# Loads of up to eight cells instead of four in a two-layer graph kernel on eight cores

## The diff under test

The constant that cuts a row, a column or the repeated loads into loads goes from 4 to 8.

```diff
 CELL = STEP_T * W
-GROUP = 4
+GROUP = 8
 BASE = 89
 SLOTS = BASE + (STEPS - 2) // STEP_T
```

## The program it belongs to

```python
def _L0_gnn_ref(input, adj, weight, bias):
    a = adj + jnp.eye(n, dtype=adj.dtype)
    d = jax.lax.rsqrt(jnp.sum(a, axis=1))
    adj_norm = d[:, None] * a * d[None, :]
    return adj_norm @ (input @ weight) + bias

def _L1_gnn_ref(z, dist_matrix, W, B):
    msg = z @ W + B
    sens = jnp.exp(-(1.0 / r - 1.0 / mu) ** 2 / (2.0 * sigma * sigma))   # r = dist_matrix, mu 1, sigma 0.5
    weights = jnp.where(dist_matrix < 1.0, sens, 0.0)
    return weights @ msg

h = jnp.maximum(_layernorm(x), 0.0)
x = x + _L0_gnn_ref(h, adj, L0_gnn_weight, L0_gnn_bias)
h = jnp.maximum(_layernorm(x), 0.0)
x = x + _L1_gnn_ref(h, adj, L1_gnn_W, L1_gnn_B)
```

## The kernel as it stood

| | |
|---|---|
| median of 2 runs | 361.41 us (360.41 to 362.42) |
| the profiled execution's own time | 360.47 us |
| span of its slowest core | 358.9 us |
| TensorE busy | 318.6 us (89%) |
| VectorE busy | 250.1 us (70%) |
| ScalarE busy | 153.3 us (43%) |
| HBM read | 79.95 MB |
| issues of `adj_cells` | 38 of 1024 KB, 10 of 768 KB, 14 of 512 KB, 46 of 256 KB |

### One profiled run, no edit

One profiled execution on the slowest core, in us unless ns is written; L12 is line 12 of the kernel. 1 busy time (PEld: TensorE's weight loads), 2 busy tenths in 40 slices (PEclk: granted clock), 3 DMA queues, 4 the chain that ended last, 5 costly groups with the idle time before them and its releaser, 6 DMA issues.

```text
span 358.9 us, 4664 instructions; the slowest of 8 cores (354.9 to 358.9 us)
## 1 busy us (share of the span) xinstructions
PE 318.6 (89%) x1132; PEld 192.2 (54%) x1132; DVE 250.1 (70%) x430; ACT 153.3 (43%) x352; POOL 2.8 (1%) x20
## 2 busy tenths in 40 slices
PE   4994792995969799999999899999998899899996
PEld 2874440553636555646464656567663566566662
DVE  0189848868696877747998999887702887884440
ACT  3333130030303033030318917999839548849500
POOL 3000000000000000000000000000000000000000
PEclk9998598798989899999999999999999999999999
DMA  7999999999999999899997927346999111100000
GB/s 171 323 319 331 326 335 336 329 331 330 329 335 330 291 258 293 289 306 295 311 338 181 317 76 273 139 154 184 279 325 351 37 57 29 32 0 1 2 0 30
DMA packets 20522, 80.52 MB, mean 224 GB/s; under 512 B 2192, under 2 KB 2704, under 8 KB 14864
## 3 DMA queue, kind: packets, MB, share of 16 engines
q1 hardware_dynamic: 19488, 79.18, 68.5%
q10 hardware_dynamic: 1008, 1.05, 1.4%
HBM read 79.95 MB, written 0.26 MB: 223 GB/s over the span
## 4 chain that ended last, share of the span: by engine, by line
PE 44%; DMA 25%; DVE 17%; issue 7%; ACT 4%; SPq 1%; DVEq 1%; ACTq 0%
DMA store<-adj_cells 24%; PE bank L550 15%; PE bank L555 11%; PE bank L630 6%; DVE row_part L851 4%; PE bank L569 4%; DVE store L907 2%; PE bank L487 2%; DVE store L946 2%; DVE row_part L861 2%; PE bank L620 1%; PE bank L502 1%; PE bank L495 1%; DMA store<-x_turned 1%; DVE store L942 1%
## 5 line engine op out<-in xcount | busy, mean ns | idle before, releaser
L550 PE MATMUL bank<-store,support 128*128 128x512 f32 x300 | 142.1, 614 | 11.6 <-DMA store<-adj_cells 9.8
L550 PEld LDWEIGHTS bank<-store,support 128*128 128x128 f32 x300 | 57.9, 198 | 73.3 <-issue 72.0
L555 PE MATMUL bank<-store,support 128*128 128x256 f32 x296 | 73.7, 400 | 11.1 <-DMA store<-adj_cells 5.9
L555 PEld LDWEIGHTS bank<-store,support 128*128 128x128 f32 x296 | 58.3, 199 | 28.7 <-issue 21.4
L851 DVE TENSOR_TENSOR row_part<-row_part,store 128x1024 f32<-128x1024 f32 x40 | 49.0, 1225 | 16.3 <-DMA store<-adj_cells 13.3
L680 ACT ACTIVATE degree<-bank 128x2 f32<-128x2 f32 (+1 forms) x15 | 2.5, 168 | 132.2 <-PE bank L532 127.0
L569 PE MATMUL bank<-store,support 128*128 128x512 f32 x64 | 28.9, 594 | 2.1 <-ACT support L706 1.5
L630 PE MATMUL bank<-store 128*128 128x512 f32 x64 | 28.5, 593 | 0.0
L913 DVE TENSOR_TENSOR store<-store 128x1024 f32<-128x1024 f32 x16 | 19.3, 1221 | 7.7 <-ACT store L722 7.6
L900 DVE TENSOR_TENSOR store<-store 128x256 f32<-128x256 f32 (+3 forms) x28 | 22.0, 787 | 2.9
L929 DVE TENSOR_TENSOR own_sum<-own_sum,store 128x512 f32<-128x512 f32 x30 | 20.7, 691 | 4.6 <-DMA store<-adj_own 2.2
(11 more groups left out here) (94 smaller groups left out, 287.9 us busy)
## 6 DMA issues: line engine op xcount, KB each, us to landing
store<-adj_cells SPq DMA_DIRECT2D x38, 1024.0 KB, 14.9
store<-adj_cells SPq DMA_DIRECT2D x46, 256.0 KB, 10.4
store<-adj_own SPq DMA_DIRECT2D x8, 1024.0 KB, 7.0
store<-adj_cells SPq DMA_DIRECT2D x10, 768.0 KB, 12.1
store<-adj_cells SPq DMA_DIRECT2D x14, 512.0 KB, 10.8
store<-x_turned SPq DMA_DIRECT2D x8, 256.0 KB, 6.7
store<-x_tiles SPq DMA_DIRECT2D x5, 256.0 KB, 2.7
store<-x_tiles ACTq DMA_DIRECT2D x3, 256.0 KB, 12.0
```

The source lines that it names most:

```text
L550: last = pe.matmul(bank[j][:, :].rearrange("p (h w) -> p h w", w=W), support[:, k, 0:D], cut, start=first, stop=False, skip_group_check=True)
L555: last = pe.matmul(bank[j][:, half], support[:, k, 0:D], store[:, slot, a, :], start=first and n == 0, stop=False, skip_group_check=True)
```

## On the chip

The kernel now needs 1.1% more time.

The changed kernel takes 365.71 us (median of 11 runs) beside 361.73 us for the kernel before on the same chip: 1.011 of its time, 95% interval 1.0077 to 1.0142. The loss is small but real.

A forecast was written before the change was run, and what follows sets the result against it. Transfers were to bound 30 to 120 us, VectorE's row sums the stretch between, TensorE 150 to 265 us. Sum: 361.4 - 1.5 + 3.2 + 2 + 1 = 366 us, range 358 to 379 us.

The forecast's parts named there:

- the three smaller ones: Fewer single sums and fixed costs on VectorE -1.5 us, loads waiting for eight slots +2 us, final repeated loads +1 us.
- The forecast's main term, +3.2 us for the grain of the waits: TensorE's waits on loads: four more cells, 1 MB, land 3.2 us later; only the last stall before saturation carries through: +3.2 us.
- the bytes stay as they are: From 30 to 120 us transfers limit at 325 to 335 GB/s; with unchanged bytes, longer loads can't shorten that.
- The wait for eight slots, +2 us: A load finding no slots at once waits for eight, where DMA share is already 0.98 and 0.90: estimated +2 us.
- a delay is carried to the end from where TensorE saturates, near 150 us: Only the last of TensorE's load waits (9.8 and 5.9 us) that stalls before saturation reaches the end: +3.2 us.
- The order of the last repeated loads: At the final repeated loads, eight cells of one column go before the other; 6.4 us more ahead, mostly hidden: +1 us.
- TensorE's products: From 150 to 265 us TensorE is busy 113 of 115 us, and its products were claimed not to change.
- The saving on VectorE by fewer single-cell sums, -1.5 us: VectorE row sums: half of 20 singles pair up, about 1 us, plus fewer fixed costs in column sums: -1.5 us.

The follow-up runs named there:

- the first comparison: The changed kernel (constant 8 instead of 4) against the kernel before on the same chip: 365.71 us beside 361.73 us, ratio 1.011.

## Afterwards

### Why the time came out at 366 us, and not for the reason given

The forecast was 366 us and the kernel takes 365.71 us (1.011 of the time before). That the sum came out is in part luck: its largest term was put down to the wrong cause, and the three smaller ones can't be found in the time. Below, the n-th degree's sum is TensorE's small product for the n-th row of cells, a mark of how far the work has come.

- **The main cause** is that the eleven loads of eight cells, eight of them of rows, each travel as one issue of 2 MB. Issued as two transfers of 1 MB under one signal, with the same slots, the same waits for all eight cells and the same sums, the kernel takes 1.0026 of the time before (1.0005 to 1.0047) instead of 1.011 (1.0077 to 1.0142): some three quarters of the loss are gone. The two ratios are from different chips, each with the kernel before beside it. Two comparisons on one chip each agree. With the eleven loads laid out in memory as two halves of 8 KB packets but still issued once, the kernel took 361.42 us, and with 8 KB packets too but every load of more than four cells issued in two, 360.15 us (358.39 us before). With only the column loads put back to four cells it took 1.0102 of the time before, and with only the row loads 1.0035. A third comparison is too uncertain to add to this: the changed kernel itself, repeated beside the 360.15 us, took 361.31 us, but the four lower of its six runs have a median of 360.69 us.
- **The forecast's main term, +3.2 us for the grain of the waits, failed as the cause it named.** It held that what waits for a load's first cell starts 3.2 us later, whatever the transfer, and took eight cells for the usual size of a load, where only eleven of 80 loads came to it. With transfers, waits and sums all put back to four cells the kernel takes 1.0047 of the time before (1.0012 to 1.0082), no better than with the transfers alone halved (1.0032 on the same chip, 0.9992 to 1.0072). The waits are there: the products that wait for the second column's first load began at 67.3 us with eight cells, instead of 61.4 us with four (slowest core of each). With columns alone put back to four cells the sixth degree's sum came at 121.8 us instead of 124.4 us, but the time was still 1.0102 of that before. The early start was lost again before the fourteenth degree.
- **The step beneath it that failed was to put the transfers themselves at no cost**, since "the bytes stay as they are". The rate did stay (330 against 335 GB/s from 30 to 60 us). But the same bytes in one issue instead of two cost most of the loss. In the traces a load also lands later: its 16 parts came 3.3 us apart instead of 1.6 us, and the same 59 cells were complete at 60.3 us instead of 58.2 us, as a load counts from its last part. The Trainium skill, in "DMA: Bandwidth & Descriptors", section "Why a DMA increments its semaphore by 16 and not by 1", says that the engines of one transfer finish independently and that only the full 16 means that all has landed. The trace agrees, with the 16 parts of one load of the changed kernel landing from 45.1 to 49.0 us (medians over cores). This late landing isn't shown to be the cost: with 8 KB packets in one issue the 59 cells were complete at 58.5 us, as with two issues, and the kernel was slow all the same.
- **The wait for eight slots, +2 us, is not seen in the time.** It was expected from 120 to 200 us, where a load that finds no free slots would wait for eight of them. From 120 to 150 us the transfers' share rose (from 0.98 to 0.99, on another chip from 0.92 to 0.95), and from 150 to 200 us it fell a little (0.90 to 0.86, and 0.89 to 0.87). A gap came at 75 to 85 us, where a column's eight cells go over those of the column before and were issued at 78.3 us instead of 70.8 us: 3.8 us without transfers on the slowest core, 2.7 us as a median over cores. It looks like the loss and isn't: with the columns alone put back to four cells the gap is 0.1 us, and the kernel takes 1.0102 of the time before; with the rows alone it is 1.8 us, and the kernel takes 1.0035.
- **That a delay is carried to the end from where TensorE saturates, near 150 us, fits the traces.** In the two kernels of the first comparison the third degree's sum is 5.2 us late, the sixth 5.1 us, the fourteenth, near 245 us, 4.9 us. On a second chip it is 5.3, 3.7 and 2.9 us. From 150 to 265 us TensorE of the changed kernel was busy 115 of 115 us there.
- **The order of the last repeated loads, eight cells of one column before the other, +1 us, can't be made out.** From the fourteenth degree's sum to the end of the traced execution it is 117.7 us before and 119.2 us after on the first chip, 118.8 us and 117.3 us on the second.
- **TensorE's products did change**, though the forecast held that they don't: 252 of 512 columns instead of 300, and 392 of 256 columns instead of 296. It cost no time that shows: in the kernel before, four wide ones took 1.72 us at 202.7 us, and the eight narrow ones behind them 1.73 us.
- **The saving on VectorE by fewer single-cell sums, -1.5 us, is in its busy time (250.1 to 248.2 us) and not in the run's.** Where the loads come late, VectorE waits for them: 23.7 us for cells ahead of its row sums, instead of 19.9 us.
- **The late start hides.** The first products come at 44.3 us instead of 36.8 us (medians over cores), since their scale stands behind the sums of eight cells. With each load of more than four cells issued in two the start was still at 42.8 us and most of the loss gone; with one issue and 8 KB packets it was at 43.0 us and the loss stayed.

What stays open: some 0.3 to 0.5% is left in every kernel that keeps the changed order and slots, with a lower bound of the interval close to zero; which of the two it is wasn't tried. And it isn't settled by what the 2 MB issue costs. Laid out so that its packets are of 8 KB, the parts of a load land as close together as before (1.6 us), and still the kernel takes 1.0091 (1.0067 to 1.0115). So the spread of the parts is a companion of the cost and not shown to be any of it. The traces are one execution each: from the fourteenth degree's sum to the end they differ by up to 4.2 us (116.6 us with every larger load issued in two, 120.8 us with every row and column load put back to four cells), about the size of the whole loss.

### What to carry to other kernels

Once transfers run at their full rate, as here, a larger one brings no rate, and it can cost time. Cut the size of a transfer apart from the size of what is waited for and computed: one signal can count two transfers, if what waits asks for the sum of both and nothing else counts into it meanwhile. Here that gave back most of what the larger load cost. And a hole in the transfers, or a wait that a trace shows, isn't the loss until a kernel without it is faster: here the kernel with the columns divided had neither the hole near 80 us nor the long wait before the second column, and it was no faster.

### What was not expected of the hardware

Transfers of 2 MB moved no more than those of 1 MB: 330 and 335 GB/s from 30 to 60 us, with all eight cores loading. The Trainium skill, in "DMA: Bandwidth & Descriptors", section "Bandwidth", has the rate grow from 1 MB to 16 MB (341 to 425 GB/s) in transfers of a single core, issued from GpSimd. Between 1 and 2 MB, under a full queue, the traces here show no such gain.

With packets of 16 KB the first part of a load landed as early and the last one later: cells 9 to 16 of the first row at 23.1 to 26.1 us, beside 23.3 to 24.9 us with 8 KB packets in the same single issue (medians over cores).
